# A GRU's 128 serial steps: the candidate's input share turned once in 16 steps, its bias carried in by a product, a first scan of 8 elements

## The chip, the cores and the metric

The kernel runs on the 8 cores of one Trainium2 chip. Each core takes two of the 16 batch rows, and the cores exchange nothing. The time is the device time of the slowest core in microseconds (us), as the median over runs.

## The reference, cut

Four stages follow each other, each added to its input: an attention layer with a mask, a second attention layer with a modulated norm, a transformer block with a feed-forward part, and a recurrence. The change touches the last one alone:

```python
def cell(h, x):
    gi = x @ W_ih + b_ih
    gh = h @ W_hh + b_hh
    i_r, i_z, i_n = jnp.split(gi, 3, axis=-1)
    h_r, h_z, h_n = jnp.split(gh, 3, axis=-1)
    r = sigmoid(i_r + h_r)
    z = sigmoid(i_z + h_z)
    n = tanh(i_n + r * h_n)
    h_new = (1.0 - z) * n + z * h
    return (h_new, h_new)
xs = jnp.swapaxes(inputs, 0, 1)          # 128 time steps, 16 rows of 256 features
_, hs = jax.lax.scan(cell, cond_2048, xs)
x = x + jnp.swapaxes(hs, 0, 1)
```

Everything is in 32-bit floats. The bias `b_hh` of the candidate stands inside the product with r, so it can't be added to the input share.

## The kernel before

Every engine runs one straight list of instructions, and semaphores order them across engines. The recurrence is the last part of each list (`gru_tensor`, `gru_scalar`, `gru_vector`), and its 128 steps depend on each other.

**Layouts.** The 256 units of each gate lie in four groups of 64 columns, and group j stands in the 32 partitions from 32j (`QUADS = 4`, `SLAB = 32`, `UNITS = 64`). The gates' sums are in this "rows" form in PSUM: of each 32 partitions, two hold the two batch rows. A VectorE transpose of 32 x 32 blocks brings them to a "columns" form, with the units along the partitions and four columns (`COLS`, two halves of the units by two batch rows). The state is kept in columns, as the stationary operand of the next step's products.

**The input's share.** It is worked out for 16 steps at a time (a block, `STEPS = 16`, `BLOCKS = 8`) by `block_share` on TensorE and `take_block` on VectorE, which adds the biases and writes `m.gi`. In steps 1 to 8 of a block TensorE works on the next block, two products a step, and VectorE takes them up in steps 10 and 11. For each step `inject(t)` (L1659) then brings two of its rows into PSUM, one step ahead, by products with a 128-column slice of an identity matrix as the stationary operand: one call for r's bank, one for z's bank, whose second 64 columns get the candidate's share.

**One step on each engine.**
- TensorE: `gates(t)` waits for the state and makes 24 calls (L1664) with a two-column stationary operand: 8 for r, 8 for the hidden share of the candidate, 8 for z. Each call is in the trace as two products, each with a weight load. Ahead of z's it waits for `ni_turned`. Then `block_share` in 8 of 16 steps, then `inject(t + 1)`.
- VectorE: transpose of the candidate's input share (L1759), of r (L1764), of the hidden share (L1766), the first scan (L1769), the transpose of z (L1771), the second scan (L1774), which makes the new state.
- ScalarE: sigmoid of r (L1719), sigmoid of z (L1721), tanh (L1723).

The scans do multiply and add along neighbouring elements, `state = a[i] * state + b[i]`. The first has triples: (0, 1, r) times the running value plus (hidden share, bias, input share), which ends in `(h_n + bias) * r + i_n`. `s.thirds` holds the summands, `s.rz` the factors. The second scan has the triples (0, -1, z) and (n, h, n), which ends in `z * (h - n) + n`, up to the order of its terms.

At step 113 TensorE also issues the products of the final residual (L1683), behind that step's shares. `gru_set_up` fills constants earlier, in the stage ahead of the feed-forward part.

Of the kernel before, what the change touches and what calls it, by code (L numbers as in the profile page):

```python
# [11 lines left out]
P = 128  # L12
# [4 lines left out]
KT = D // P  # L17
# [1594 lines left out]
class Recurrence:  # L1612
# [5 lines left out]
    def __init__(self, m, sem):  # L1618
        w = Space(m.cond_w)
        self.states = w.take((N + 2) * STRIDE)  # L1620
        self.r_cols, self.z_rows = w.take(UNITS), w.take(UNITS)
        self.thirds = w.take(3 * UNITS)
        self.rz = w.take(3 * COLS)
        self.z3 = w.take(3 * UNITS)
        self.npre = w.take(3 * COLS)
        self.res = w.take(B * D)
        self.gi = m.gi[:].rearrange("p c (g f) -> p c g f", g=4)
        names = ("cleared first bias block_ps gi injected r_ps h_ps z_ps ni_turned r_turned z_rows n_and_z r_and_hidden npre state "
                 "back_ps copied copied_too stored").split()
        (self.cleared, self.set_s, self.bias_s, self.block_ps, self.gi_s, self.injected, self.r_ps, self.h_ps, self.z_ps, self.ni_turned,  # L1630
         self.r_turned, self.z_rows_s, self.nz_s, self.pair_s, self.npre_s, self.state_s, self.back_ps, self.copied, self.copied_too,
         self.stored) = [sem("gru_" + n) for n in names]
        self.triples = lambda t: self.states[:, STRIDE * (t + 1):STRIDE * (t + 1) + 3 * COLS]
        self.triple = lambda t: self.triples(t).rearrange("p (c s) -> p c s", s=3)
        self.bank = lambda g, t: m.ps[:, g + t % 2, 0:UNITS]


def gru_tensor(nc, pe, m, s, feed):
    w_quads = m.w_hh[:].rearrange("p k (g j f) -> p k j g f", g=3, j=QUADS)
    w_r, w_z, w_h = w_quads[:, :, :, 0], w_quads[:, :, :, 1], w_quads[:, :, :, 2]  # L1640
    w_in = m.w_ih[:].rearrange("p k (g j f) -> p k j g f", g=3, j=QUADS)

# [9 lines left out]

    def inject(t):
# [62 lines left out]
def gru_scalar(nc, act, m, s):  # L1716
    for t in range(N):
        act.wait_ge(s.r_turned, t + 1)
        nc.scalar.activation(s.rz.rearrange("p (c s) -> p c s", s=3)[:, :, 2], s.r_cols[:, 0:COLS], ACT.Sigmoid).then_inc(s.pair_s, 1)  # L1719
# [3 lines left out]
        nc.scalar.activation(s.triple(t)[:, :, 0:3:2], s.npre.rearrange("p (c s) -> p c s", s=3)[:, :, 2:3].broadcast_to([P, COLS, 2]),  # L1723
# [18 lines left out]
def gru_vector(nc, dve, m, s):  # L1742
    v = nc.vector
    spread = lambda x: x.rearrange("p (c k) -> p k c", k=KT)
    z_cols = s.z3.rearrange("p (c k s) -> p k c s", k=KT, s=3)[:, :, :, 2]
    third = lambda i: s.thirds.rearrange("p (c k s) -> p k c s", k=KT, s=3)[:, :, :, i]

    def take_block(c, part):

        dve.wait_ge(s.block_ps, 2 * (c + 1))  # L1750
        v.tensor_tensor(m.gi[:, c, (0, 2 * UNITS)[part]:(UNITS, 4 * UNITS)[part]], m.ps[:, s.GI + c % 2, s.PARTS[part]],  # L1751
                        m.gi_bias[:, 0, s.PARTS[part]], ALU.add).then_inc(s.gi_s, 1)
# [71 lines left out]
```

## Time and profile before

| What | us |
|---|---|
| median of three runs | 460.15 |
| the three runs | 460.15, 457.5, 463.52 |
| profiled execution: span of its slowest core, core 3 | 454.7 |
| its own time | not among the three runs; the median is 5.45 above its span |
| spans of its eight cores | 441.8 to 454.7 |
| core 3: TensorE busy / VectorE / ScalarE / GpSimd | 398.5 / 268.9 / 152.6 / 33.0 |
| core 3: first gates of the recurrence; last second scan | 226.52; 449.88 |

Times in the trace run from the first instruction of the core. TensorE is PE in the rows, its weight loads PEld, VectorE DVE, ScalarE ACT, GpSimd POOL. A product's end in the trace is modelled, and products overlap. An idle time in brackets is that of the engine ahead of the instruction, with the engine and line that ended it.

### The profile page before, as it was taken

To read this page: it belongs to the slowest core of one execution; us is meant where nothing else is said; L and a number is where in the kernel's file an instruction comes from. 1 tells how busy PE (TensorE), PEld (TensorE's weight loads), DVE (VectorE), ACT (ScalarE), POOL (GpSimd) and SP (SyncE) were. 2 spreads that over 40 slices of the span, in tenths; PEclk is the share of its full clock that TensorE was granted. 3 is DMA by queue.
4 is the path that set the end of the run, shared out by engine and by line. 5 is a ranking of instruction groups with operands and counts; after the bars stand their busy time and mean duration, and the time that the engine had idled before them with its cause. 6 is when DMAs were issued, how large, how long until landed. Compare 5 with 4: busy or idle time off the path is not lost.

```text
span 454.7 us, 18588 instructions; the slowest of 8 cores (441.8 to 454.7 us)
## 1 busy us (share of the span) xinstructions
PE 398.5 (88%) x8342; PEld 306.9 (67%) x8342; DVE 268.9 (59%) x975; ACT 152.6 (34%) x627; POOL 33.0 (7%) x45
## 2 busy tenths in 40 slices
PE   6999998457699999988899898988989889898886
PEld 2567654223387999978877776767767777676765
DVE  5235633634435323423288787787878878787774
ACT  2212445127522323242433333333333333333332
POOL 6100000540002000201000000000000000000000
PEclk8556999688999999999999999999999999999998
DMA  5997000930000000000000000000000000000000
GB/s 124 273 253 221 4 1 10 406 138 1 0 2 1 0 1 2 0 2 1 2 3 5 4 4 3 5 5 4 4 4 4 5 4 4 5 4 3 5 4 25
DMA packets 9315, 17.61 MB, mean 39 GB/s; under 512 B 2963, under 2 KB 7443, under 8 KB 8980
## 3 DMA queue, kind: packets, MB, share of 16 engines
q1 hardware_dynamic: 8804, 16.24, 11.7%
q8 instruction: 65, 1.06, 1.0%
q10 hardware_dynamic: 432, 0.20, 0.2%
q14 instruction: 14, 0.11, 0.1%
HBM read 16.17 MB, written 0.26 MB: 36 GB/s over the span
## 4 chain that ended last, share of the span: by engine, by line
PE 38%; DVE 26%; issue 7%; POOL 0%; ACT 0%; POOLq 0%; DVEq 0%
PE ps L1664 15%; PE ps L1269 6%; DVE cond_w L1766 6%; DVE cond_w L1771 6%; DVE cond_w L1764 6%; DVE cond_w L1774 4%; PE ps L1659 4%; DVE cond_w L1769 4%; PE ps L1273 3%; PE ps L1316 2%; PE ps L1647 1%; PE ps L1283 1%; PE ps L1304 1%; PE ps L1489 1%; PE ps L1498 1%
## 5 line engine op out<-in xcount | busy, mean ns | idle before, releaser
L1664 PE MATMUL ps<-w_hh,cond_w 128*2 128x64 f32 x6144 | 109.3, 219 | 22.2 <-DVE cond_w L1774 17.4
L1664 PEld LDWEIGHTS ps<-w_hh,cond_w 128*2 128x2 f32 x6144 | 85.4, 85 | 46.5 <-DVE cond_w L1774 46.2
L1659 PE MATMUL ps<-gi,window 128*128 128x64 f32 (+1 forms) x512 | 91.1, 300 | 0.7 <-DVE gi L1751 0.7
L1659 PEld LDWEIGHTS ps<-gi,window 128*128 128x128 f32 x512 | 66.7, 190 | 17.3 <-issue 6.5
L1719 ACT ACTIVATE cond_w<-cond_w 128x4 f32<-128x4 f32 x128 | 26.6, 208 | 136.5 <-DVE cond_w L1764 136.5
L1764 DVE STREAM_TRANSPOSE cond_w<-ps 128x64 f32<-128x64 f32 x128 | 32.3, 252 | 35.4 <-PE ps L1664 35.3
L1759 DVE STREAM_TRANSPOSE cond_w<-ps 128x64 f32<-128x64 f32 x128 | 37.1, 290 | 2.5 <-PE ps L1659 0.9
L1766 DVE STREAM_TRANSPOSE cond_w<-ps 128x64 f32<-128x64 f32 x128 | 38.1, 298 | 0.0
L1771 DVE STREAM_TRANSPOSE cond_w<-cond_w 128x64 f32<-128x64 f32 x128 | 37.6, 294 | 0.0
L884 DVE TENSOR_REDUCE work<-ps 128x2 f32<-128x512 f32 x32 | 20.7, 688 | 18.9 <-PE ps L376 18.8
L1723 ACT ACTIVATE cond_w<-cond_w 128x8 f32<-128x8 f32 x128 | 26.8, 209 | 13.0
L1269 PE MATMUL ps<-work,big 128*128 128x128 f32 x256 | 30.2, 275 | 0.6 <-DVE work L1393 0.6
L1269 PEld LDWEIGHTS ps<-work,big 128*128 128x128 f32 x256 | 29.4, 192 | 0.9 <-DVE work L1393 0.8
L376 PE MATMUL ps<-big 32*128 32x256 f32 x128 | 29.2, 549 | 0.9 <-DVE work L884 0.8
L1721 ACT ACTIVATE cond_w<-ps 128x64 f32<-128x64 f32 x128 | 28.7, 225 | 0.0
L692 ACT ACTIVATE big<-ps 128x512 f32<-128x512 f32 x32 | 17.4, 595 | 27.9 <-PE ps L412 27.9
L1769 DVE TENSOR_TENSOR_SCAN cond_w<-cond_w 128x12 f32<-128x12 f32 x128 | 23.4, 183 | 4.4
L1774 DVE TENSOR_TENSOR_SCAN cond_w<-cond_w 128x12 f32<-128x12 f32 x128 | 23.4, 183 | 4.4
L376 PEld LDWEIGHTS ps<-big 32*128 32x128 f32 x128 | 20.0, 262 | 8.1 <-issue 3.2
L412 PE MATMUL ps<-big 32*128 32x256 f32 x128 | 20.7, 430 | 1.1 <-ACT big L692 1.1
L1348 ACT ACTIVATE work<-ps,cols 128x128 f32<-128x128 f32 x32 | 11.3, 366 | 26.2 <-DVE cols L1411 26.2
L1647 PE MATMUL ps<-w_ih,x3T 128*32 128x64 f32 (+1 forms) x256 | 19.7, 246 | 0.5 <-DVE x3T L1571 0.5
(187 smaller groups left out, 441.6 us busy)
## 6 DMA issues: line engine op xcount, KB each, us to landing
big<-in_L_cond_qkv_w SPq DMA_DIRECT2D x1, 6144.0 KB, 18.7
ring<-in_L_cond_out_w SPq DMA_DIRECT2D x1, 2048.0 KB, 11.8
ring<-in_L_cond_ffn_w SPq DMA_DIRECT2D x2, 1024.0 KB, 14.4
cond_w<-in_L_cond_ada_w SPq DMA_DIRECT2D x1, 1536.0 KB, 9.9
w_qkv<-in_L_cond_W_qkv SPq DMA_DIRECT2D x1, 768.0 KB, 9.1
w_ih<-in_L_cond_W_ih SPq DMA_DIRECT2D x1, 768.0 KB, 12.3
w_hh<-in_L_cond_W_hh SPq DMA_DIRECT2D x4, 192.0 KB, 8.1
cond_w<-in_L_cond_W_emb SPq DMA_DIRECT2D x1, 512.0 KB, 6.1
```

The costliest lines, as they stand in the source:

```text
L376: mm = nc.tensor.matmul(bank(A_BANKS[n % RING0], q * D, (q + 1) * D), q1[group(j), b, s, q * P:(q + 1) * P], kk[group(j), b, s, v], start= ...
L1269: mm = nc.tensor.matmul(bank(at, h * P, (h + 1) * P), s.wqkv[:, k, part, (4 * g + h) * P:(4 * g + h + 1) * P], s.x1T[:, k], start=(k == 0) ...
L1659: mm = nc.tensor.matmul(m.ps[:, g + t % 2, 0:s.gi[:, c, f].free_size()], m.window[:, B * at:B * at + P], s.gi[:, c, f], start=True, stop=F ...
L1664: return nc.tensor.matmul(m.ps[SLAB * j:SLAB * j + B, g + t % 2, 0:w.free_size()], state, w, tile_position=(0, SLAB * j), skip_group_check ...
L1721: nc.scalar.activation(s.z_rows, s.bank(s.Z, t), ACT.Sigmoid).then_inc(s.z_rows_s, 1)
L1723: nc.scalar.activation(s.triple(t)[:, :, 0:3:2], s.npre.rearrange("p (c s) -> p c s", s=3)[:, :, 2:3].broadcast_to([P, COLS, 2]), ACT.Tanh ...
L1759: v.transpose(third(2), m.ps[:, s.Z + t % 2, UNITS:2 * UNITS]).then_inc(s.ni_turned, 1)
L1764: v.transpose(spread(s.r_cols), s.bank(s.R, t)).then_inc(s.r_turned, 1)
L1766: v.transpose(third(0), s.bank(s.HID, t)).then_inc(s.pair_s, 1)
L1769: v.tensor_tensor_scan(s.npre, s.rz, s.thirds[:, 0:3 * COLS], 0.0, ALU.mult, ALU.add).then_inc(s.npre_s, 1)
L1771: v.transpose(z_cols, s.z_rows).then_inc(s.nz_s, 1)
L1774: v.tensor_tensor_scan(s.states[:, STRIDE * (t + 2) - 1:STRIDE * (t + 2) - 1 + 3 * COLS], s.z3[:, 0:3 * COLS], s.triples(t), 0.0, ALU.mult ...
```

## The change

The candidate's input share leaves z's bank. `turn_inputs` transposes it for a whole block at once, straight from `m.gi`, in step 12 of the block ahead (and once before the first step), into every second slot of `s.sums`. A step's first scan then reads 8 neighbouring elements there: pairs of (hidden share, input share), with (0, r) as factors. The hidden bias is brought into the hidden share's bank by a product, as the input shares are. `inject` no longer uses a 128-column stationary operand: for each of three banks it makes four calls, one for each group of 32 partitions, with a two-column slice of the identity, 12 calls a step for 2. All 24 calls of `gates` now add to what is in the bank. The semaphores `injected` and `ni_turned` and both their waits go; `in_turned` is new, waited for at a block's first step. The transpose of r is written without gaps and its sigmoid picks out the four columns. The transpose of the hidden share writes every fourth element instead of every sixth. In the set-up a transpose of the bias and two small fills go.

```diff
 def inject(t):
     c, at = divmod(t, STEPS)
     if at == 0:
         pe.wait_ge(s.gi_s, 2 * (c + 1))
-    for g, f in ((s.R, slice(0, 1)), (s.Z, slice(2, 4))):
-        mm = nc.tensor.matmul(m.ps[:, g + t % 2, 0:s.gi[:, c, f].free_size()], m.window[:, B * at:B * at + P],
-                              s.gi[:, c, f], start=True, stop=False, skip_group_check=True)
-    mm.then_inc(s.injected, 1)
+    for g, rows in ((s.R, s.gi[:, c, 0]), (s.HID, hidden_bias), (s.Z, s.gi[:, c, 1])):
+        for j in range(QUADS):
+            product(g, t, j, m.ident[:, SLAB * j + B * at:SLAB * j + B * at + B], rows, start=True, stop=False)
...
 def gates(t):
...
-            if g == s.Z:
-                pe.wait_ge(s.ni_turned, t + 1)
             for k in range(KT):
                 for j in range(QUADS):
-                    mm = product(g, t, j, state[:, k, :, 1], w_g[:, k, j], start=(g == s.HID and k == 0), stop=(k == KT - 1))
+                    mm = product(g, t, j, state[:, k, :, 1], w_g[:, k, j], start=False, stop=(k == KT - 1))
...
+    def turn_inputs(c):
+        dve.wait_ge(s.gi_s, 2 * (c + 1))
+        v.transpose(s.slots(s.sums_at(STEPS * c), 1), m.gi[:, c, 2 * UNITS:3 * UNITS]).then_inc(s.in_turned, 1)
...
+    turn_inputs(0)
     for t in range(N):
-        dve.wait_ge(s.injected, t + 1)
-        v.transpose(third(2), m.ps[:, s.Z + t % 2, UNITS:2 * UNITS]).then_inc(s.ni_turned, 1)
         c, at = divmod(t, STEPS)
         if c + 1 < BLOCKS and 10 <= at <= 11:
             take_block(c + 1, at - 10)
+        if c + 1 < BLOCKS and at == 12:
+            turn_inputs(c + 1)
         dve.wait_ge(s.r_ps, t + 1)
-        v.transpose(spread(s.r_cols), s.bank(s.R, t)).then_inc(s.r_turned, 1)
+        v.transpose(s.r_cols, s.bank(s.R, t)).then_inc(s.r_turned, 1)
         dve.wait_ge(s.h_ps, t + 1)
-        v.transpose(third(0), s.bank(s.HID, t)).then_inc(s.pair_s, 1)
+        v.transpose(s.slots(s.sums_at(t), 0), s.bank(s.HID, t)).then_inc(s.pair_s, 1)
+        if at == 0:
+            dve.wait_ge(s.in_turned, c + 1)
         dve.wait_ge(s.pair_s, 2 * (t + 1))
-        v.tensor_tensor_scan(s.npre, s.rz, s.thirds[:, 0:3 * COLS], 0.0, ALU.mult, ALU.add).then_inc(s.npre_s, 1)
+        v.tensor_tensor_scan(s.npre, s.rz, s.sums[:, s.sums_at(t):s.sums_at(t) + 2 * COLS], 0.0, ALU.mult, ALU.add).then_inc(s.npre_s, 1)
```

with `s.sums_at(t) = 2 * UNITS * (t // STEPS % 2) + 2 * COLS * (t % STEPS)`, the place of step t's pairs, and `s.slots(at, i)` the i-th element of each pair from there.

## Rows read from the trace of the kernel before

**Rows 1.** The page's chain that ended last, shares of the span by line

```profile
PE ps L1664 15%; PE ps L1269 6%; DVE cond_w L1766 6%; DVE cond_w L1771 6%; DVE cond_w L1764 6%; DVE cond_w L1774 4%; PE ps L1659 4%; DVE cond_w L1769 4%; PE ps L1273 3%; PE ps L1316 2%; PE ps L1647 1%; PE ps L1283 1%; PE ps L1304 1%; PE ps L1489 1%; PE ps L1498 1%
```

**Rows 2.** Busy time by stretch, core 3: from:to, length, engines (instructions), clock, DMA

```profile
260.00:290.00 30.00, 27.17 (x960) 21.75 (x948) 23.96 (x106) 10.08 (x51) 0.00 (x0) 1.00 0.02 5
```

**Rows 3.** One step in order of time: start, length, engine, line, [idle before]

```profile
304.93 0.85 PE L1664 MATMUL ps<-w_hh,cond_w 128*2 128x64 f32 x48 [0.24 <-DVE cond_w L1774]
305.40 0.25 DVE L1764 STREAM_TRANSPOSE cond_w<-ps 128x64 f32<-128x64 f32 x1 [0.33 <-PE ps L1664]
305.62 0.30 DVE L1766 STREAM_TRANSPOSE cond_w<-ps 128x64 f32<-128x64 f32 x1
305.69 0.21 ACT L1719 ACTIVATE cond_w<-cond_w 128x4 f32<-128x4 f32 x1 [1.05 <-DVE cond_w L1764]
...
305.71 0.71 PE L1659 MATMUL ps<-gi,window 128*128 128x64 f32 x4
305.85 0.23 ACT L1721 ACTIVATE cond_w<-ps 128x64 f32<-128x64 f32 x1
305.96 0.18 DVE L1769 TENSOR_TENSOR_SCAN cond_w<-cond_w 128x12 f32<-128x12 f32 x1
306.10 0.29 DVE L1771 STREAM_TRANSPOSE cond_w<-cond_w 128x64 f32<-128x64 f32 x1
306.17 0.21 ACT L1723 ACTIVATE cond_w<-cond_w 128x8 f32<-128x8 f32 x1
306.43 0.18 DVE L1774 TENSOR_TENSOR_SCAN cond_w<-cond_w 128x12 f32<-128x12 f32 x1
306.53 0.28 DVE L1759 STREAM_TRANSPOSE cond_w<-ps 128x64 f32<-128x64 f32 x1
...
306.67 0.85 PE L1664 MATMUL ps<-w_hh,cond_w 128*2 128x64 f32 x48 [0.25 <-DVE cond_w L1774]
```

**Rows 4.** Line L1774 alone: minimum, median, maximum ns, first and last start

```profile
L1774 DVE TENSOR_TENSOR_SCAN cond_w<-cond_w x128: 182/183/184, 228.0 to 449.9; 128x12 f32<-128x12 f32 x128
```

**Rows 5.** VectorE by line and shape: count, busy us, mean ns, idle before

```profile
L1766 DVE STREAM_TRANSPOSE cond_w<-ps 128x64 f32<-128x64 f32 x128 | 38.1, 298 | 0.0
...
L1759 DVE STREAM_TRANSPOSE cond_w<-ps 128x64 f32<-128x64 f32 x128 | 37.1, 290 | 2.5 <-PE ps L1659 0.9
...
L1764 DVE STREAM_TRANSPOSE cond_w<-ps 128x64 f32<-128x64 f32 x128 | 32.3, 252 | 35.4 <-PE ps L1664 35.3
...
L1769 DVE TENSOR_TENSOR_SCAN cond_w<-cond_w 128x12 f32<-128x12 f32 x128 | 23.4, 183 | 4.4
...
L205 DVE STREAM_TRANSPOSE work<-ps 128x384 f32<-128x384 f32 x1 | 0.6, 582 | 2.4 <-PE ps L196 2.4
...
L205 DVE STREAM_TRANSPOSE work<-ps 128x128 f32<-128x128 f32 x1 | 0.3, 318 | 0.9 <-PE ps L196 0.9
```

**Rows 6.** In order of time, ahead of the first step

```profile
225.34 0.42 DVE L1751 TENSOR_TENSOR gi<-ps,gi_bias 128x64 f32<-128x64 f32 x2 [1.14 <-PE ps L1647]
...
225.90 0.68 PE L1659 MATMUL ps<-gi,window 128*128 128x64 f32 x4 [0.70 <-DVE gi L1751]
...
226.52 0.87 PE L1664 MATMUL ps<-w_hh,cond_w 128*2 128x64 f32 x48
```

**Rows 7.** The page's costliest groups, the recurrent products

```profile
L1664 PE MATMUL ps<-w_hh,cond_w 128*2 128x64 f32 x6144 | 109.3, 219 | 22.2 <-DVE cond_w L1774 17.4
```

**Rows 8.** In order of time, the step with the residual's products

```profile
424.69 1.11 PE L1683 MATMUL ps<-window,x3T 128*128 128x128 f32 x8
...
424.87 0.18 DVE L1774 TENSOR_TENSOR_SCAN cond_w<-cond_w 128x12 f32<-128x12 f32 x1
...
425.73 0.85 PE L1664 MATMUL ps<-w_hh,cond_w 128*2 128x64 f32 x48
```

**Rows 9.** The page's DMA queues, the one of TensorE's instructions

```profile
q8 instruction: 65, 1.06, 1.0%
```

**Rows 10.** Busy time by stretch, core 0, as in rows 2

```profile
100.00:104.00 4.00, 1.87 (x14) 0.85 (x14) 1.78 (x5) 2.70 (x12) 0.00 (x0) 1.00 0.00 0
```

More of the change, by code:

```diff
@@ L1621, in __init__ @@
         self.r_cols, self.z_rows = w.take(UNITS), w.take(UNITS)
-        self.thirds = w.take(3 * UNITS)
-        self.rz = w.take(3 * COLS)
+        self.sums = w.take(3 * 2 * UNITS)
         self.z3 = w.take(3 * UNITS)
-        self.npre = w.take(3 * COLS)
+        self.rz = w.take(2 * COLS)
+        self.npre = w.take(2 * COLS)
         self.res = w.take(B * D)
         self.gi = m.gi[:].rearrange("p c (g f) -> p c g f", g=4)
-        names = ("cleared first bias block_ps gi injected r_ps h_ps z_ps ni_turned r_turned z_rows n_and_z r_and_hidden npre state "
+        names = ("cleared first bias block_ps gi in_turned r_ps h_ps z_ps r_turned z_rows n_and_z r_and_hidden npre state "
                  "back_ps copied copied_too stored").split()
-        (self.cleared, self.set_s, self.bias_s, self.block_ps, self.gi_s, self.injected, self.r_ps, self.h_ps, self.z_ps, self.ni_turned,
+        (self.cleared, self.set_s, self.bias_s, self.block_ps, self.gi_s, self.in_turned, self.r_ps, self.h_ps, self.z_ps,
          self.r_turned, self.z_rows_s, self.nz_s, self.pair_s, self.npre_s, self.state_s, self.back_ps, self.copied, self.copied_too,
          self.stored) = [sem("gru_" + n) for n in names]
+        self.triple = lambda t: self.states[:, STRIDE * (t + 1):STRIDE * (t + 1) + 3 * COLS].rearrange("p (c s) -> p c s", s=3)
         self.triples = lambda t: self.states[:, STRIDE * (t + 1):STRIDE * (t + 1) + 3 * COLS]
-        self.triple = lambda t: self.triples(t).rearrange("p (c s) -> p c s", s=3)
         self.bank = lambda g, t: m.ps[:, g + t % 2, 0:UNITS]
+        self.turned_cols = lambda cols: cols.rearrange("p (k c) -> p c k", k=KT)[:, 0:B]
+        self.sums_at = lambda t: 2 * UNITS * (t // STEPS % 2) + 2 * COLS * (t % STEPS)
+        self.slots = lambda at, i: self.sums[:, at:at + 2 * UNITS].rearrange("p (c k s) -> p k c s", k=KT, s=2)[:, :, :, i]
 def gru_tensor(nc, pe, m, s, feed):
@@ L1641, in gru_tensor @@
     w_in = m.w_ih[:].rearrange("p k (g j f) -> p k j g f", g=3, j=QUADS)
+    hidden_bias = m.gi_bias[:, 1, 2 * UNITS:3 * UNITS]
     def block_share(c, part, k, quads=range(QUADS)):
@@ L1651, in block_share, with product @@
             mm.then_inc(s.block_ps, 1)
+    def product(g, t, j, state, w, **flags):
+        return nc.tensor.matmul(m.ps[SLAB * j:SLAB * j + B, g + t % 2, 0:UNITS], state, w,
+                                tile_position=(0, SLAB * j), skip_group_check=True, **flags)
     def inject(t):
@@ L1718, in gru_scalar @@
         act.wait_ge(s.r_turned, t + 1)
-        nc.scalar.activation(s.rz.rearrange("p (c s) -> p c s", s=3)[:, :, 2], s.r_cols[:, 0:COLS], ACT.Sigmoid).then_inc(s.pair_s, 1)
+        nc.scalar.activation(s.rz.rearrange("p (b k s) -> p b k s", k=KT, s=2)[:, :, :, 1], s.turned_cols(s.r_cols),
+                             ACT.Sigmoid).then_inc(s.pair_s, 1)
         act.wait_ge(s.z_ps, t + 1)
@@ L1731, in gru_set_up @@
     v.memset(s.rz, 0.0)
-    v.memset(s.z3, 0.0).then_inc(s.cleared, 1)
+    v.memset(s.z3, 0.0)
     v.memset(s.states[:, 0:2 * STRIDE], 0.0).then_inc(s.cleared, 1)
-    dve.wait_ge(s.cleared, 2)
+    dve.wait_ge(s.cleared, 1)
     dve.wait_ge(m.gru_loaded, 16 * GRU_LOADS)
-    v.memset(s.rz.rearrange("p (c s) -> p c s", s=3)[:, :, 1], 1.0)
-    v.transpose(s.thirds.rearrange("p (c k s) -> p k c s", k=KT, s=3)[:, :, :, 1], m.gi_bias[:, 1, 2 * UNITS:3 * UNITS])
     v.memset(s.z3[:, 0:3 * COLS].rearrange("p (c s) -> p c s", s=3)[:, :, 1], -1.0)
@@ L1743, in gru_vector @@
     v = nc.vector
-    spread = lambda x: x.rearrange("p (c k) -> p k c", k=KT)
     z_cols = s.z3.rearrange("p (c k s) -> p k c s", k=KT, s=3)[:, :, :, 2]
-    third = lambda i: s.thirds.rearrange("p (c k s) -> p k c s", k=KT, s=3)[:, :, :, i]
     def take_block(c, part):
         dve.wait_ge(s.block_ps, 2 * (c + 1))
-        v.tensor_tensor(m.gi[:, c, (0, 2 * UNITS)[part]:(UNITS, 4 * UNITS)[part]], m.ps[:, s.GI + c % 2, s.PARTS[part]],
+        v.tensor_tensor(m.gi[:, c, s.PARTS[part]], m.ps[:, s.GI + c % 2, s.PARTS[part]],
                         m.gi_bias[:, 0, s.PARTS[part]], ALU.add).then_inc(s.gi_s, 1)
+    def turn_inputs(c):
+        dve.wait_ge(s.gi_s, 2 * (c + 1))
+        v.transpose(s.slots(s.sums_at(STEPS * c), 1), m.gi[:, c, 2 * UNITS:3 * UNITS]).then_inc(s.in_turned, 1)
     dve.wait_ge(s.bias_s, 1)
```

5 lines of the change are left out of this document (1 added, 4 removed).

## The prediction, made before the change was run

> **What bounds the kernel now.** I read the chain that ended last first, by line [rows 1]: the recurrent products of L1664 are its largest line (15%), and the four small VectorE lines of the step (L1764, L1766, L1771, L1774) follow, so the recurrence is a large part of the end and its 128 steps are serial. The table by stretches [rows 2] then shows that in this stage no engine is full in a useful sense: TensorE is busy 27.17 of 30 us, VectorE 23.96, ScalarE 10.08, at a granted clock of 1.00. Busy shares cannot say which of these waits counts, so the third view is one step in order of time [rows 3], and the whole prediction rests on it. From one set of recurrent products (304.93) to the next (306.67) it takes 1.74 us, and the scan of L1774 stands 128 times between 228.0 and 449.9 [rows 4], 1.747 us apart on average: the step shown is the usual one.
>
> What is to be seen in it is that three chains leave the products and only one is late everywhere. I follow the update gate z back from the next step. The products start at 306.67, 0.06 after the second scan (L1774, 306.43 + 0.18). That scan starts 0.04 after the transpose of z (L1771, 306.10 + 0.29 = 306.39), while the tanh (L1723) ended at 306.38: both are near, the transpose is the later. The transpose of z starts 0.02 after the sigmoid of z ends (L1721, 305.85 + 0.23 = 306.08). And that sigmoid starts 0.07 after the last of the 48 products (304.93 + 0.85 = 305.78). So:
>
> products 0.85, lag 0.07, sigmoid 0.23, lag 0.02, transpose 0.29, lag 0.04, scan 0.18, lag 0.06: together 1.74 us.
>
> That is the whole step, with nothing left over. The reset gate and the candidate run beside it: transpose of r (L1764), sigmoid of r (L1719), transpose of the hidden share (L1766), first scan (L1769), tanh (L1723). They could only come into the sum if the transpose of z were held by the first scan, which stands ahead of it on VectorE, rather than by the sigmoid of z. The scan ends at 306.14 and the transpose starts at 306.10, 0.04 before that. VectorE can start an instruction earlier than this: L1759 at 306.53 starts 0.08 before its predecessor ends (306.61), with nothing else to wait for [rows 3]. So the first scan has about 0.04 us of room, and the sigmoid of z is what ends the wait.
>
> **The change part by part.** Durations come from the profiled execution, span 454.7 us on its slowest core; the median of the runs is 460.15 (457.5 to 463.52), 5.45 above that span. I take changes from the trace as differences and apply them to the median.
>
> *The transpose that goes* (L1759, one per step). It runs at 306.53 to 306.81, after the second scan and before the products of r are ready (the transpose of r came at 305.40 of its own step, so the next is due at 307.14). It covers nothing and delays nothing: 0. TensorE's wait for it, ahead of the z products, goes too. By the step shown it was satisfied before those products came up (32 of 48 products after 306.67, about 0.57 us by 0.85 for 48, so at 307.24). 0. In its place one transpose in 16 steps stands on VectorE at the thirteenth step of a block, in the same hole (306.61 to 307.14, 0.53 us, against 0.29): behind it waits only the transpose of r. 0. The wait for the share at a block's first step is met four steps before. 0.
>
> *The first scan* has 8 elements for 12 (183 ns, [rows 5]). Its saving lies between 0 and 61 ns (a third); off the chain: 0. *The transpose of the hidden share* now writes every fourth element instead of every sixth. Contiguous transposes of L205 take 318 ns for 128 elements and 582 for 384, 1.03 ns an element, so 252 for 64; L1764 at every second element takes 252 too, and L1766 at every sixth 298. The new one lies between; I take 275, in the middle, and off the chain it is worth 0. *The transpose of r* is made contiguous: 252 already is the contiguous time, 0; *its sigmoid* still handles 4 elements a partition, 0.
>
> *The products that carry the shares in.* Now two calls with a full 128-column stationary operand, 4 TensorE products in the trace (each call is two), 0.71 us from 305.71. After: 12 calls with two columns, 24 products, shaped like those of L1664, at most 0.85/48 x 24 = 0.43 us. They are issued behind the gates' products and done by about 306.14, where the next gates start at 306.67. What hides them is TensorE's wait for the second scan, from 305.78 to 306.67; they would cost only beyond 0.89 us. The hidden bias joins the same way and its first product no longer starts the bank, which takes no instruction away. 0 in a step.
>
> In two places this work does stand on the path. Ahead of the first step TensorE goes from 225.90 to 226.52 through the shares before the gates start [rows 6]: 0.62 us, after between 0.43 and 0.21 (the next product need not wait for the tail of the last, and one product with its tail is 0.219 long [rows 7]), a gain of 0.2 to 0.4, I take 0.3. The transpose of the first block's share is put behind L1751 there and is done some 0.3 us later, long before r is read. At step 113 the products of the residual (L1683) follow the shares, and the gates start at 425.73 though their scan ended at 425.05 [rows 8]: TensorE itself is late. With 0.43 for 0.71 the residual moves up by up to 0.28: I take 0.2. In the set-up a transpose of the bias and two short memsets go, in the stage ahead, where TensorE is the busy engine: 0.
>
> Sum: 127 steps x 0 - 0.3 - 0.2 = -0.5 us; 460.15 - 0.5 = **459.6 us**.
>
> **The rivals.**
>
> *Faster, VectorE's order.* If the transpose of z is after all held by the first scan, a shorter hidden transpose and scan bring it forward, but only until the sigmoid of z holds it: it starts 0.02 after that [rows 3], so at most 0.02 x 128 = 2.6 us, 457.0. For it: the transpose of z overlaps its predecessor as L1766 does L1764 (0.03). Against: the 0.08 of L1759. 0.03.
>
> *Faster, the switch of shape.* TensorE changes twice a step between the full stationary operand and the four column groups, after the change never. The start of the gates lags VectorE by 0.06, where ScalarE lags it by 0.03 (306.14 to 306.17): if the switch is in that difference, 0.03 x 128 = 3.8 us, 455.8. Against: TensorE had been idle 0.25 us there and could have switched in it. The Trainium skill, TensorEngine Tiling (Array Packing), section Key Properties, says that a change of tiling mode drains the engine; by that rule two drains a step go, one of them hidden behind the gates. 0.03.
>
> *Slower, the supply of TensorE's instructions.* A step has 52 products now, each with its weight load: 104 instructions, and 112 in the eight steps of a block that also compute the next block. After: 144 (152). The fastest that the trace shows sustained is 112 in 1.74 us, 15.5 ns each; in bursts, 96 within 0.85 us, under 9 ns [rows 3]. The change needs 12.1 ns. If sustained supply stops between, every ns above 12.1 costs 0.144 x 127 = 18 us; at 15.5 ns it would be 2.23 us a step and 522 us; halfway, 490. The instruction queue speaks the same way but milder: 65 packets of 16 KB, 1.0% of 16 engines' span, 1.1 us each [rows 9], against 3.1 us in which the new step uses one up (4.3 now). Against it: the burst. 0.05. The Trainium skill, Runtime: NRT & Kernel Launch, section Instruction fetch mechanics, has fetch hidden because the sequencer needs some 20 cycles for an instruction, and Advanced Engine Details and Errata, Clock Domains, gives that sequencer 1.2 GHz. An estimate from the two pages is 16.7 ns, 2.4 us a step and 544 us; the trace disagrees, as 112 instructions already pass in 1.74 us.
>
> *Slower, the clock.* TensorE would be busy some 70% of a step (0.85 + 0.43 and a tail, of 1.74) instead of 90%. If the granted clock fell to 1.2 GHz, the gates would take up to 0.85 longer, up to 108 us, some 560. Against: core 0 held 1.00 where TensorE was busy 1.87 of 4 us [rows 10]. 0.03.
>
> *Slower, the hidden transpose.* A write at every fourth element could be worse than at every sixth. It decides from 0.04 us on, 340 ns; the neighbours on both sides take 252 and 298. Twice 298 would give +0.26 a step, 492. 0.02.
>
> **How the numbers follow.** The forecast has the rest, 0.84, with the scatter of the three runs shown, -2.7 and +3.4 about 459.6: 457 to 463. Widened to most of the two faster rivals it is **456.5 to 463**. Outside are the three slower rivals (0.10) and a few hundredths of the rest. Two per cent, 9.2 us, is about what a measurement of this kernel can tell from no change. Faster by that: no case reaches it but an unforeseen one, 0.02. Slower: the three slower rivals, less their mild ends, 0.09. Within: 0.89.
>
> **What would show it.** Right: the step stays at 1.74 us with the same eight terms; TensorE's idle time ahead of the gates grows from 0.25 to about 0.5 us; VectorE loses the 37 us of L1759 [rows 5] and the time stays. The hidden transpose reads 252 to 298 ns, and the transpose of z still starts 0.02 behind its sigmoid. Wrong: a z transpose that moves up, a shorter lag from second scan to gates, products spread out over more than 0.85 us or gaps inside them (supply), a granted clock below 1.00 after 226 us.

## The result: slower by 9 per cent, and the profile after

The changed kernel takes 502.14 us (median of four runs, 497.03 to 507.09), the kernel before, on the same chip, 458.82 (four runs, 455.31 to 463.52). The ratio is 1.0895, with a 95% interval of 1.0792 to 1.0999. Some executions of any kernel here run longer, with a lower granted clock on some cores, and the ratios leave these out while the medians have them, so a ratio can differ from the quotient of two medians. The forecast of 459.6 was missed by 42.5 us, and the upper end of its range, 463, by 39.

The loss lies in the recurrence. The scan that makes the new state (L1774 before, L1782 now) stands 128 times; from its first start to its last the kernel before takes 221.8 to 222.0 us on all eight cores, 221.9 on the slowest [rows 4]. The two rows are the same line of the kernel after on its slowest core and on its quickest (minimum, median, maximum ns, first and last start).

```profile
L1782 DVE TENSOR_TENSOR_SCAN cond_w<-cond_w x128: 182/183/184, 219.5 to 491.7; 128x12 f32<-128x12 f32 x128
...
L1782 DVE TENSOR_TENSOR_SCAN cond_w<-cond_w x128: 182/183/184, 212.8 to 477.1; 128x12 f32<-128x12 f32 x128
```

They say 272.2 and 264.3 us; the median of the eight cores is 270.8, 49 above before. The step went from 1.747 to 2.143 us on the slowest cores (272.2/127). What is left between 49 and the 43 of the medians lies ahead of the recurrence: the first scan came at 228.0 on the slowest core before [rows 4] and at 219.5 here, and it varies by core (215.2 to 228.0 before, 212.8 to 219.5 here).

The page of the kernel after says as much in its own way: the queue that carries TensorE's instructions, the chain that ended last by engine, and the recurrent products (of before: [rows 7, 9]). The last row is the chain by engine on the page of before.

```profile
span 496.6 us, 23594 instructions; the slowest of 8 cores (482.1 to 496.6 us)
...
q8 instruction: 85, 1.39, 1.2%
...
PE 37%; DVE 21%; issue 16%; ACT 2%; POOL 0%; DVEq 0%; POOLq 0%
...
L1660 PE MATMUL ps<-w_hh,cond_w 128*2 128x64 f32 x6144 | 124.1, 223 | 70.7 <-DVE cond_w L1782 47.0
...
PE 38%; DVE 26%; issue 7%; POOL 0%; ACT 0%; POOLq 0%; DVEq 0%
```

"Issue" on the chain is time in which an engine waited for nothing that the profile shows: 16% of 496.6 us, for 7% of 454.7 before. A single product is as long as before (223 ns, 219 in [rows 7]), but the idle time ahead of the products has grown from 22.2 to 70.7 us. Of it 47.0 is the wait for the scan, for 17.4 before (with the shorter shares TensorE is ready sooner, 0.54 us ahead of the gates for 0.25), and most of the rest is new.

The next view is the kernel after in order of time, with the start of the first step, then a step in which TensorE never stops (319.64 to 321.38, called undisturbed below) and a late one (331.41 on); the columns are those of [rows 3].

```profile
217.65 0.29 PE L1660 MATMUL ps<-gi,window 128*2 128x64 f32 x8 [0.69 <-DVE gi L1751]
...
217.98 0.85 PE L1660 MATMUL ps<-w_hh,cond_w 128*2 128x64 f32 x48
...
319.64 0.85 PE L1660 MATMUL ps<-w_hh,cond_w 128*2 128x64 f32 x48 [0.54 <-DVE cond_w L1782]
...
320.56 0.22 ACT L1725 ACTIVATE cond_w<-ps 128x64 f32<-128x64 f32 x1
...
320.81 0.29 DVE L1779 STREAM_TRANSPOSE cond_w<-cond_w 128x64 f32<-128x64 f32 x1
...
321.14 0.18 DVE L1782 TENSOR_TENSOR_SCAN cond_w<-cond_w 128x12 f32<-128x12 f32 x1
...
321.38 0.55 PE L1660 MATMUL ps<-w_hh,cond_w 128*2 128x64 f32 x25 [0.55 <-DVE cond_w L1782]
...
322.20 0.46 PE L1660 MATMUL ps<-w_hh,cond_w 128*2 128x64 f32 x20 [0.27 <-issue]
...
325.93 0.78 PE L1660 MATMUL ps<-w_hh,cond_w 128*2 128x64 f32 x42 [0.27 <-issue]
...
329.38 0.22 PE L1660 MATMUL ps<-gi,window 128*2 128x64 f32 x2 [0.70 <-issue]
...
331.41 0.67 PE L1660 MATMUL ps<-w_hh,cond_w 128*2 128x64 f32 x33 [0.41 <-DVE cond_w L1782]
...
333.11 0.35 PE L1660 MATMUL ps<-w_hh,cond_w 128*2 128x64 f32 x12 [1.04 <-issue]
...
333.57 0.22 ACT L1725 ACTIVATE cond_w<-ps 128x64 f32<-128x64 f32 x1 [1.20 <-PE ps L1660]
...
333.82 0.29 DVE L1779 STREAM_TRANSPOSE cond_w<-cond_w 128x64 f32<-128x64 f32 x1 [1.22 <-ACT cond_w L1725]
...
334.15 0.18 DVE L1782 TENSOR_TENSOR_SCAN cond_w<-cond_w 128x12 f32<-128x12 f32 x1
```

The undisturbed step is the old one, 1.74 us with the same eight terms. In the late step the state is there and its first 33 products run, but then TensorE stands for 1.04 us in the middle of a run of products that have no semaphore wait between them, and sigmoid, transpose and scan follow 1.2 us late. Of the 127 steps on this core 49 take 1.73 to 1.76 us, 74 over 1.80, and the longest 3.22.

The resumes after such stops (322.20, 325.93, 329.38, 333.11) are what to look at. The table by stretches is cut at them (and at two earlier ones): from:to, length, then busy time and, as x, the instructions of TensorE's products and of its weight loads, and behind the other engines the granted clock.

```profile
315.00:318.47 3.47, 2.18 (x128) 1.81 (x129) 1.84 (x8) 0.80 (x4) 0.00 (x0) 1.00 0.02 5
318.47:322.19 3.72, 2.37 (x128) 1.81 (x128) 1.87 (x8) 0.97 (x6) 0.00 (x0) 1.00 0.02 4
322.19:325.92 3.73, 2.42 (x128) 1.86 (x128) 2.00 (x9) 1.18 (x6) 0.00 (x0) 1.00 0.02 4
325.92:329.38 3.46, 2.35 (x128) 1.98 (x129) 2.28 (x10) 1.19 (x6) 0.00 (x0) 1.00 0.02 5
329.38:333.11 3.73, 2.28 (x129) 1.91 (x129) 1.84 (x8) 0.80 (x4) 0.00 (x0) 1.00 0.02 4
```

From one resume to the next TensorE runs 128 products and 128 weight loads (an instruction at a border is counted on one side or the other): 256 instructions, whatever step they belong to, and it takes 3.62 us on average. The DMA view holds the other half: first one such stretch, 329.38 to 333.11, in 40 slices of 0.093 us (a packet is booked in the slice in which it starts), then the instruction queue over 230 to 490 us.

```profile
GB/s 0 0 0 0 0 0 0 0 0 0 0 176 0 0 0 0 0 0 0 0 0 0 0 0 0 0 0 0 0 0 0 0 0 0 0 0 0 0 0 0
...
q8 instruction: 1, 0.02, 1.9%
...
q8 instruction: 70, 1.15, 1.9%
```

One packet of 16 KB (1.15 MB by 70) belongs to each stretch, one every 3.71 us (260/70). It starts in the twelfth slice, 1.03 to 1.12 us after TensorE resumed, takes 1.13 us (1.9% of 16 engines' 3.73 us), and the next 256 instructions begin some 1.5 us after its end. The whole cycle is over three times the packet's time.

The waits over the whole execution put a sum on it: engine and line, what it waited for, us in total, times, longest.

```profile
PEld ps L1660 <- DVE cond_w L1782: 66.1, 101, 0.8
...
PEld ps L1660 <- issue: 60.8, 65, 1.5
...
PE ps L1660 <- issue: 47.3, 58, 1.3
```

TensorE's products stood 58 times, 47.3 us together, for nothing but their own instructions. The recurrence is 50.3 us longer than [rows 4] on these two cores. The two sums need not be equal: the stop that ended at 329.38, for one, stood partly beside the wait for the scan that started at 329.12.

### The profile page after: what moved, and what is told of

Read it like the earlier page. It is cut to its first block, busy times and chain, and to the rows that moved or that the text cites. A ratio compares the mean times of both kernels' runs of the same rounds, so it can differ in the third digit from the quotient of the medians.

```text
span 496.6 us, 23594 instructions; the slowest of 8 cores (482.1 to 496.6 us)
## 1 busy us (share of the span) xinstructions
PE 367.1 (74%) x10902; PEld 287.4 (58%) x10902; DVE 242.0 (49%) x853; ACT 152.1 (31%) x627; POOL 33.0 (7%) x45
## 4 chain that ended last, share of the span: by engine, by line
PE 37%; DVE 21%; issue 16%; ACT 2%; POOL 0%; DVEq 0%; POOLq 0%
PE ps L1660 21%; PE ps L1269 6%; DVE cond_w L1779 5%; DVE cond_w L1772 5%; DVE cond_w L1782 4%; DVE cond_w L1770 3%; DVE cond_w L1777 3%; PE ps L1273 3%; PE ps L1316 2%; PE ps L1283 1%; PE ps L1304 1%; ACT cond_w L1725 1%; PE ps L1489 1%; PE ps L1498 1%; PE ps L1653 1%
## 5 line engine op out<-in xcount | busy, mean ns | idle before, releaser
L1660 PE MATMUL ps<-w_hh,cond_w 128*2 128x64 f32 x6144 | 124.1, 223 | 70.7 <-DVE cond_w L1782 47.0
L1660 PEld LDWEIGHTS ps<-w_hh,cond_w 128*2 128x2 f32 x6144 | 92.8, 86 | 98.0 <-DVE cond_w L1782 66.1
L1660 PE MATMUL ps<-gi,window 128*2 128x64 f32 x2048 | 83.3, 221 | 17.4 <-issue 16.7
L1770 DVE STREAM_TRANSPOSE cond_w<-ps 128x64 f32<-128x64 f32 x128 | 32.0, 250 | 85.3 <-PE ps L1660 85.3
L1660 PEld LDWEIGHTS ps<-gi,window 128*2 128x2 f32 x2048 | 55.2, 85 | 20.9 <-issue 20.7
L1660 PE MATMUL ps<-gi_bias,window 128*2 128x64 f32 x1024 | 50.0, 221 | 7.4 <-issue 7.3
L1772 DVE STREAM_TRANSPOSE cond_w<-ps 128x64 f32<-128x64 f32 x128 | 38.6, 301 | 11.0 <-PE ps L1660 10.8
L1660 PEld LDWEIGHTS ps<-gi_bias,window 128*2 128x2 f32 x1024 | 27.7, 86 | 8.9 <-issue 8.9
L1782 DVE TENSOR_TENSOR_SCAN cond_w<-cond_w 128x12 f32<-128x12 f32 x128 | 23.4, 183 | 4.7
L1777 DVE TENSOR_TENSOR_SCAN cond_w<-cond_w 128x8 f32<-128x8 f32 x128 | 22.4, 175 | 5.0
L1653 PE MATMUL ps<-w_ih,x3T 128*32 128x64 f32 (+1 forms) x256 | 21.8, 246 | 1.8 <-issue 1.3
```

Of the source, the lines that this page charges most:

```text
L1653: mm = nc.tensor.matmul(m.ps[SLAB * j:SLAB * (j + 1), s.GI + c % 2, s.PARTS[part]], m.x3T[:, k, SLAB * c:SLAB * (c + 1)], w_in[:, k, j, ga ...
L1770: v.transpose(s.r_cols, s.bank(s.R, t)).then_inc(s.r_turned, 1)
L1772: v.transpose(s.slots(s.sums_at(t), 0), s.bank(s.HID, t)).then_inc(s.pair_s, 1)
L1777: v.tensor_tensor_scan(s.npre, s.rz, s.sums[:, s.sums_at(t):s.sums_at(t) + 2 * COLS], 0.0, ALU.mult, ALU.add).then_inc(s.npre_s, 1)
L1782: v.tensor_tensor_scan(s.states[:, STRIDE * (t + 2) - 1:STRIDE * (t + 2) - 1 + 3 * COLS], s.z3[:, 0:3 * COLS], s.triples(t), 0.0, ALU.mult ...
```

## The experiments

Two theories were compared. *Supply*: TensorE is given its instructions a page of 256 at a time, and the change has more of them a step than arrive in 1.74 us. *Array time and the rest*: the short products, the fuller hidden bank, the new transposes or the clock make the step longer by what they do. The length of the recurrence, first to last scan, is the sharper measure, since it was 222 us on every core before. By their times alone, the intervals of wide_shares, one_bank_by_four and before_four_long reach from about 1 or below to over 1.02, and it is the recurrence that tells them apart. The last column but one is worked out as instructions x 127 steps x 14.3 ns, a rate chosen to fit the rows that have more than 130.

| Kernel | TensorE instructions a step | Recurrence, us: median (eight cores) | at 14.3 ns each | Time, us (ratio to before) |
|---|---|---|---|---|
| before | 107.5 | 221.9 (221.8 to 222.0) | 195 | 458.82 |
| no_bias_product | 107.5 | 222.1 (221.9 to 222.3) | 195 | 458.09 (0.9978) |
| wide_shares | 111.5 | 224.4 (224.2 to 224.7) | 202 | 460.81 (1.015) |
| wide_shares_again | 111.5 | 224.3 (224.2 to 224.7) | 202 | 462.48 |
| one_bank_by_four | 123.5 | 225.3 (223.7 to 228.7) | 224 | 461.89 (1.0131) |
| before_four_long | 123.5 | 232.0 (229.9 to 232.7) | 224 | 468.07 (1.0248) |
| two_banks_by_four | 135.5 | 244.9 (244.1 to 246.9) | 246 | 477.45 (1.0593) |
| after | 147.5 | 270.8 (264.3 to 272.2) | 268 | 502.14 (1.0895) |
| before_ten_short | 147.5 | 268.4 (266.7 to 271.3) | 268 | 507.15 (1.1207) |
| after_twelve_more | 195.5 | 352.0 (347.1 to 354.4) | 355 | 588.95 (1.2983) |

Instructions are products and weight loads as the trace counts them, with the 8 of the next block's share averaged over the steps. The ratios of the experiments go by the kernel before in the same comparison: 457.31 us (seven runs) for wide_shares, two_banks_by_four and the two built on before, 458.69 (17 runs) for the other four.

**The change with wide calls.** Each of the three shares comes in by one call with a 128-column stationary operand; all else is as after.

```diff
-            for j in range(QUADS):
-                product(g, t, j, m.ident[:, SLAB * j + B * at:SLAB * j + B * at + B], rows, start=True, stop=False)
+            nc.tensor.matmul(m.ps[:, g + t % 2, 0:UNITS], m.window[:, B * at:B * at + P], rows, start=True, stop=False,
+                             skip_group_check=True)
```

> All of the change stays except the shape of the shares' products: each of the three shares (r, hidden bias, z) comes in by one call with a 128-column stationary operand, 3 calls a step for 12. TensorE's instructions a step: 96 + 12, and 3.5 on average for the next block, 111.5 for 147.5 in the changed kernel. Supply theory: TensorE stops at every 256th instruction until the next 16 KB of its list have come, which takes 3.4 to 4.1 us from one such stop to the next (mean 3.72), 14.5 ns an instruction; 111.5 need 1.62 us, less than the 1.74 of the chain through z, so the step goes back to 1.74 us and the time to that of the kernel before, about 459 us (455 to 463). Rival, VectorE: if the new layouts of transposes and scan cost the time, it stays near 502. Rival, bias and banks: if adding on top of a bias brought in by a product slows the gates, it stays well above 459, as that is still done.

Measured: 460.81 us, ratio 1.015 (0.9851 to 1.0449), recurrence 224.4. Some 46 of the 49 us are gone with the 36 instructions, though the new layout, the transposes, the bias product and the scan are all still there. The loss goes with the twelve short calls; whether by their number or by something else in them, the next runs tell.

**Two of three banks by short calls.** The shares of r and z come in by four calls each, the bias by one wide call.

```diff
-            for j in range(QUADS):
+            if g in (s.R, s.Z):
+                for j in range(QUADS):
...
+            else:
+                nc.tensor.matmul(m.ps[:, g + t % 2, 0:UNITS], m.window[:, B * at:B * at + P], rows, start=True, stop=False,
```

> The changed kernel with r's and z's shares by four two-column calls each and the hidden bias by one wide call: 9 calls a step, 96 + 36 + 3.5 = 135.5 instructions. Supply theory: 135.5 x 14.5 = 1.97 us a step, 0.23 over 1.74, times 127 = 29 us: about 488 us (480 to 496). A rival in which each of the twelve short calls costs the same would give 459 + 43 x 8/12 = 488 too, so this run tests the size, not the cause; a rival in which the bias in the hidden bank is what costs gives 459.

Measured: 477.45 us (475.69 to 480.07), ratio 1.0593 (1.046 to 1.0726), recurrence 244.9. The expectation was too high by 10 us. Some 6 of them are in the recurrence, 23 us longer instead of 29: the rate is nearer 14.3 ns an instruction than the 14.5 that it took (3.4 us over 127 steps). The rest lies outside: the kernel before was taken at 459 and ran at 457.31, and the medians are 20.1 apart. At 14.3 ns there is a threshold near 122 instructions a step (221.9 us / 127 / 14.3 ns), under which pages arrive in time. 13.5 above it cost 23 us, 25.5 cost 49.

**The kernel before with ten short products.** They multiply weights by an identity slice into columns of PSUM that nothing reads, and bring the instructions to the 147.5 of after; nothing else is changed.

```diff
+        for i in range(10):
+            j = i % QUADS
+            nc.tensor.matmul(m.ps[SLAB * j:SLAB * j + B, s.HID + t % 2, 256:256 + 64], m.ident[:, SLAB * j:SLAB * j + B],
+                             m.w_hh[:, 0, 0:64], start=True, stop=True, tile_position=(0, SLAB * j), skip_group_check=True)
```

> The kernel before with 10 calls a step added to the shares: two-column stationary operand, 64 columns moving, into columns of the hidden bank that nobody reads (extra work, the output is the same). Instructions 96 + 8 + 40 + 3.5 = 147.5, as in the changed kernel; nothing else of the change is in it. Supply theory: the step averages 2.14 us and the time is as after the change, about 502 us (495 to 510), with TensorE stopping at every 256th instruction. Rivals VectorE and banks: 459, since the products end inside TensorE's idle time.

Measured: 507.15 us (503.07 to 510.95), ratio 1.1207 (1.0937 to 1.1477), recurrence 268.4 against 270.8 of after. The time is above that of after all the same: here the first scan came at 229.3 on the slowest core, there at 219.5. Its TensorE in order of time stops in the same way, in the middle of the gates' products:

```profile
332.98 0.28 PE L1668 MATMUL ps<-w_hh,cond_w 128*2 128x64 f32 x5
333.70 0.78 PE L1668 MATMUL ps<-w_hh,cond_w 128*2 128x64 f32 x42 [0.44 <-issue]
```

The number of instructions makes the loss with no part of the change in it. These ten stand beside the wide calls of before, so part of the array time discussed next is in this run too.

**The kernel before with four long products.** The same array columns (4 x 160 for 10 x 64), in 16 more instructions instead of 40.

```diff
+        for i in range(4):
+            j = i % QUADS
+            nc.tensor.matmul(m.ps[SLAB * j:SLAB * j + B, s.HID + t % 2, 256:256 + 160], m.ident[:, SLAB * j:SLAB * j + B],
+                             m.w_hh[:, 0, 0:160], start=True, stop=True, tile_position=(0, SLAB * j), skip_group_check=True)
```

> The kernel before with 4 calls a step added that move 160 columns each: the same 640 columns as the ten short calls, in 16 instructions instead of 40, into the same unread columns. 96 + 8 + 16 + 3.5 = 123.5 instructions. Supply theory: 1.79 us a step on average, about 0.05 x 127 = 6 us over the kernel before, 465 us (458 to 472). Rival, array time: if it is the streaming of more columns through two-column operands that delays the gates, it costs as much as the ten short calls, near 502.

Measured: 468.07 us (458.58 to 472.71), ratio 1.0248 (0.991 to 1.0586), recurrence 232.0. Array time alone, which would have given about what the ten short ones gave, is out. But most of the 10 us are not the supply's either. In each of seven blocks the eight steps that also compute the next block's share take, where no stop falls into them, 1.81 to 1.83 us (the first four) and 1.91 to 1.94 (the last four) for 1.74. That is some 7.2 us on every core, at fixed places. Core 0 in order of time, a plain step and the first kind:

```profile
304.13 0.71 PE L1663 MATMUL ps<-gi,window 128*128 128x64 f32 x4
...
304.58 0.18 DVE L1778 TENSOR_TENSOR_SCAN cond_w<-cond_w 128x12 f32<-128x12 f32 x1
...
304.82 0.85 PE L1668 MATMUL ps<-w_hh,cond_w 128*2 128x64 f32 x48
...
305.97 0.71 PE L1663 MATMUL ps<-gi,window 128*128 128x64 f32 x4
...
306.32 0.18 DVE L1778 TENSOR_TENSOR_SCAN cond_w<-cond_w 128x12 f32<-128x12 f32 x1
...
306.61 0.87 PE L1668 MATMUL ps<-w_hh,cond_w 128*2 128x64 f32 x48
```

In the plain step the gates start 0.06 after the scan's end (304.76). In the other they start 0.11 after it (306.50), with no idle time ahead of them: the shares' products came up at 305.97 only and the gates follow at once behind them, 0.64 after that, where the plain step leaves them 0.69. There TensorE's own work sets the end. In the last four the shares come up 0.64 ahead of the gates too, and the gates start 0.23 after the scan's end (315.32, 315.96 and 315.73 on this core). What is left, 0.8 to 3.6 us by core, lies in late steps at other places, where TensorE also stops between the gates' products: at 317.73 on the slowest core its weight loads had waited 0.38 us for issue. So the supply gave some 3 us where 6 were expected and array time 7 that the expectation did not count, and that the time lies inside its range is luck.

**The bias product alone undone.** The block transpose of the input share stays; the bias is again in the scan's triples (12 elements), and r and z get two wide calls of 64 columns. The diff is cut: the layout of the triples and the first product of the hidden bank go back with it.

```diff
-        for g, rows in ((s.R, s.gi[:, c, 0]), (s.HID, hidden_bias), (s.Z, s.gi[:, c, 1])):
-            for j in range(QUADS):
-                product(g, t, j, m.ident[:, SLAB * j + B * at:SLAB * j + B * at + B], rows, start=True, stop=False)
+        for g, rows in ((s.R, s.gi[:, c, 0]), (s.Z, s.gi[:, c, 1])):
+            nc.tensor.matmul(m.ps[:, g + t % 2, 0:UNITS], m.window[:, B * at:B * at + P], rows, start=True, stop=False,
+                             skip_group_check=True)
...
-        v.tensor_tensor_scan(s.npre, s.rz, s.sums[:, s.sums_at(t):s.sums_at(t) + 2 * COLS], 0.0, ALU.mult, ALU.add).then_inc(s.npre_s, 1)
+        v.tensor_tensor_scan(s.npre, s.rz, s.sums[:, s.sums_at(t):s.sums_at(t) + 3 * COLS], 0.0, ALU.mult, ALU.add).then_inc(s.npre_s, 1)
```

> From the change only the block's transpose of the input share is kept: r's and z's shares come in by one wide call each (8 TensorE instructions, 64 columns moving), the hidden bias stays in the first scan's triples (12 elements), filled in once ahead of the steps. 96 + 8 + 3.5 = 107.5 instructions a step, as in the kernel before. It tests the part of the prediction that held VectorE's work off the path: the transpose that goes (37 us of busy time) is worth nothing, the step is 1.74 us and the time that of the kernel before within 1%. Rival: if VectorE's order did bind the step, up to 2.6 us faster or more. Supply theory: no stall beyond those of the kernel before.

Measured: 458.09 us (12 runs) against 458.69 (17 runs), ratio 0.9978 (0.9919 to 1.0038), recurrence 222.1. One transpose a step is gone from VectorE, and it is worth nothing: it was off the chain, as the prediction had it.

**The wide calls once more.** The kernel of the first experiment, beside the last one.

> The kernel of wide_shares once more, beside no_bias_product: it has 4 more instructions a step (111.5). Supply theory: in steps that also compute the next block there are 116, and 256 of them are used up in 3.84 us, within the 3.4 to 4.1 us that a page takes, so some pages come late: 2 to 4 us slower than no_bias_product, about 0.7%. If the supply had nothing to do with it, equal.

Measured: 462.48 us (450.72 to 465.97) against 458.69; there is no ratio for it. The recurrence is 224.3, 2.4 more than before and 2.2 more than with no_bias_product. The size was expected, but not the cause: the waits for issue are the same as before. First the kernel with wide calls (235 to 453 us), then the kernel before (230 to 448 us):

```profile
PEld ps L1669 <- issue: 5.6, 28, 0.2
```

```profile
PEld ps L1659 <- issue: 5.6, 28, 0.2
```

No product of either waits for issue, and packets come every 4.04 us (54 in 218) and 4.11 us (53 in 218). The late steps are the sixth to ninth of each of the seven blocks that also compute the next block's share, 1.79 to 1.82 us each, 28 steps in all; the rest are at 1.74 to 1.79 but for a few at the ends. That is some 28 x 0.06 = 1.7 us at fixed places, where a page's end would wander over the steps. It is array time, as with the long products: in such a step on core 0 the gates start at 229.23, 0.32 after the last of the shares' products came up (228.91) and 0.13 after their scan's end; in a plain one (234.59) it is 0.47 and 0.06. No run changes that alone. The step with the residual's products, 2.59 us for 2.37 before, adds 0.2.

**One bank by short calls.** z's share by four calls, r's and the bias by one wide call each: 123.5 instructions, as with the four long products, without their array time.

```diff
+            if g in (s.Z,):
+                for j in range(QUADS):
+                    product(g, t, j, m.ident[:, SLAB * j + B * at:SLAB * j + B * at + B], rows, start=True, stop=False)
+            else:
+                nc.tensor.matmul(m.ps[:, g + t % 2, 0:UNITS], m.window[:, B * at:B * at + P], rows, start=True, stop=False,
```

> The changed kernel with only z's share by four short calls, r's and the hidden bias by one wide call each: 96 + 24 + 3.5 = 123.5 instructions a step, as many as with four long calls added to the kernel before (1.82 us a step there). Supply theory: 1.82 us a step, 467 us (462 to 472). If each short call cost the same (43 us for 12), it would be 459 + 14 = 473.

Measured: 461.89 us (456.53 to 464.18), ratio 1.0131 (1.0002 to 1.026), recurrence 225.3, just under the expected range. 123.5 is just above the threshold: packets come every 3.65 us (60 in 219), and on the slowest core 7 of 127 steps are over 1.80 us, the one with the residual's products and six at wandering places. In one of the six (2.08 us) the gates' weight loads stop for 0.29 us in their middle, at 363.61, and the gates take 1.22 us instead of 0.85. With as many instructions the four long products made the recurrence 10.1 us longer and not 3.4, so some 7 of those are not supply. Nor is there a fixed price for a short call: four of them cost 3.4 us of the recurrence, eight 23 and twelve 49.

**The kernel after with twelve more short products.** They go into columns that nothing reads, as above.

```diff
+        for i in range(12):
+            j = i % QUADS
+            nc.tensor.matmul(m.ps[SLAB * j:SLAB * j + B, s.HID + t % 2, 256:256 + 64], m.ident[:, SLAB * j:SLAB * j + B],
+                             m.w_hh[:, 0, 0:64], start=True, stop=True, tile_position=(0, SLAB * j), skip_group_check=True)
```

> The changed kernel with 12 more short calls a step into unread columns: 96 + 96 + 3.5 = 195.5 instructions. Supply theory: 195.5 x 14.5 = 2.84 us a step, 1.10 over 1.74, times 127 = 140 us: about 598 us (585 to 610), a step proportional to the number of instructions. In TensorE's own time the 24 share calls end some 0.87 us after the transpose of r starts, ahead of the next gates (1.27), so by its array alone nothing is added to the 502 of the changed kernel.

Measured: 588.95 us (two runs), ratio 1.2983 (1.2903 to 1.3063), recurrence 352.0. Its waits (235 to 580 us) and its instruction queue over the same stretch:

```profile
PE ps L1660 <- issue: 85.5, 66, 1.9
...
PE ps L1670 <- issue: 34.6, 28, 1.7
```

```profile
q8 instruction: 95, 1.56, 1.8%
```

95 packets in 345 us are one every 3.63 us, as in after (3.71), though a step now has a third more instructions. The page cycle hardly moves, and the step follows from it: 195.5/256 x 3.63 = 2.77 us, where the trace has 352.0/127 = 2.77.

## Why the prediction was wrong, point by point

**The step that failed** is "The products that carry the shares in ... 0 in a step": they cost 0.40 us a step (2.143 for 1.747). It weighed the 24 products by the time that they take on the array, 0.43 us at most, and in the undisturbed step that still holds. What it gave away is the rival beside it, the supply of TensorE's instructions, which it described rightly, with the sign that then came (gaps inside the products), and put at 0.05. Its ground against was the burst, 96 instructions within 0.85 us [rows 3]. But 96 instructions fit into one page of 256, and a burst of them says nothing of the rate at which pages come. The packet, 1.1 us each [rows 9], against 3.1 us in which the new step uses a page up, it took for a mild sign only. But the packet is less than a third of the cycle: 1.0 us ahead of its start and 1.5 behind its end add some 2.5, so that a page came every 3.6 to 3.7 us. A page lasted 4.11 us before, so the kernel before had some 0.4 us of room and the change asked for 1.0. The rival's own formula holds: at the measured 14.3 ns, 2.2 above its 12.1, it gives 40 us more, some 499 for the measured 502. That its 15.5 was no limit but only the most that before had asked for, the prediction could not tell from that trace, and it let the doubt fall on the wrong side.

**What holds the step** was right: the chain through z. 49 steps have its 1.74 us, and without the twelve short calls the step is at 1.75 to 1.77 (222.1/127, 224.4/127).

**VectorE's work at 0** was right. These are its lines in the kernel after by shape, from 219 to 495 us (columns of [rows 5]).

```profile
L1772 DVE STREAM_TRANSPOSE cond_w<-ps 128x64 f32<-128x64 f32 x127 | 38.2, 301 | 11.0 <-PE ps L1660 10.8
L1779 DVE STREAM_TRANSPOSE cond_w<-cond_w 128x64 f32<-128x64 f32 x128 | 37.3, 291 | 17.7 <-ACT cond_w L1725 17.7
L1770 DVE STREAM_TRANSPOSE cond_w<-ps 128x64 f32<-128x64 f32 x127 | 31.8, 250 | 84.7 <-PE ps L1660 84.7
...
L1777 DVE TENSOR_TENSOR_SCAN cond_w<-cond_w 128x8 f32<-128x8 f32 x128 | 22.4, 175 | 5.0
```

The shorter scan saves 8 ns of 183, at the low end of the 0 to 61 allowed. The transpose of r is as long without gaps (250, 252 before). The hidden transpose reads 301 ns: the 275 taken was wrong, and so, by 3 ns, was the bound of 298. Neither reaches the chain, and no_bias_product, which drops the same transpose, has a ratio of 0.9978.

**The two places on the path.** Ahead of the first step the shares take 217.65 to 217.98, 0.33 us, for 0.62 in [rows 6]: a gain of 0.29, 0.3 predicted. At step 113 the gates started at 461.98 after a scan that ended at 461.41, 0.57 late for 0.68 in [rows 8]: 0.1 in place of 0.2.

**The other rivals.** The transpose of z starts 0.03 after its sigmoid's end (320.81 after 320.78), not earlier than before, so VectorE's order gives nothing. The lag from second scan to gates is 0.06 (321.32 to 321.38), though TensorE no longer switches shape: that rival gives nothing either. The hidden transpose stayed far under the 340 ns at which it would decide.

**The clock** did fall, and the prediction had held it at 1.00; it isn't the cause. Stretches of half a microsecond on the slowest core (the third number from the right is the granted clock; 1.00 is 2.4 GHz, 0.50 is 1.2), and below them three of 30 us:

```profile
276.50:277.00 0.50, 0.00 (x0) 0.00 (x0) 0.46 (x3) 0.21 (x1) 0.00 (x0) 1.00 0.00 0
277.00:277.50 0.50, 0.00 (x0) 0.00 (x0) 0.00 (x0) 0.00 (x0) 0.00 (x0) 1.00 0.00 0
277.50:278.00 0.50, 0.27 (x20) 0.27 (x24) 0.00 (x0) 0.00 (x0) 0.00 (x0) 1.00 0.00 0
278.00:278.50 0.50, 0.47 (x35) 0.28 (x20) 0.05 (x1) 0.31 (x2) 0.00 (x0) 0.91 0.00 0
278.50:279.00 0.50, 0.00 (x0) 0.00 (x0) 0.47 (x3) 0.01 (x1) 0.00 (x0) 0.50 0.15 33
...
280.00:310.00 30.00, 21.64 (x1080) 17.87 (x1072) 16.51 (x72) 8.20 (x44) 0.00 (x0) 0.91 0.02 5
310.00:340.00 30.00, 19.39 (x1045) 15.49 (x1030) 17.07 (x76) 8.64 (x45) 0.00 (x0) 1.00 0.02 4
340.00:370.00 30.00, 18.59 (x1036) 15.04 (x1040) 16.52 (x73) 8.34 (x42) 0.00 (x0) 1.00 0.02 5
```

TensorE stood for over a microsecond for a page (to 277.73), ran again, and then the clock went to 0.50, for some 7 us. The 30 us with most of that stretch hold 1080 products, more than the 1045 and 1036 at full clock, so the low clock shows no loss there. That the page lasts longer there and the stop is saved fits this, but was not tried. Of the eight cores, the recurrence takes 270.9 us at a mean clock of 0.99 (core 0) and 269.6 at 0.97 (core 2); before, at 1.00, it was 221.9.

## What to carry to other kernels

Count an engine's instructions, not only their time: in a stretch that repeats, divide the page (256 instructions here) by the instructions of a step and ask whether that many steps last longer than the page cycle, which a trace with stops shows and the packet's own time does not. A burst inside a step proves only what was there already. Where the engine has array time to spare, as here, one wide product for a bank is cheaper than four narrow ones, though each of the four is shorter.

## What the runs showed of the hardware that was not expected

TensorE is given its instructions in pages of 256, and over a long stretch a page every 3.6 to 3.7 us is the most that it got: 3.71 us at 147.5 instructions a step, 3.66 at 135.5 (65 packets in 238 us), 3.63 at 195.5. The Trainium skill, Runtime: NRT & Kernel Launch, section Instruction fetch mechanics, describes blocks of 16 KiB with 256 instructions, the next of them fetched while the current one runs, and calls the cost of crossing a block "mostly hidden". The trace agrees with the size of the block. It disagrees on the cost where a block would be used up in less than 3.6 us: the products stood up to 1.3 us at one crossing, 47.3 us in all, and here the measurement decides.

The hidden transpose, which writes every fourth 4-byte element, takes 301 ns, as long as at every sixth (298) and not between that and every second (252, [rows 5]). The Trainium skill, Advanced Engine Details and Errata, section Memory Cachelines, has lines of 16 bytes in SBUF and full speed from two hits on a line on. By that rule every second 4-byte element is free and every fourth is not. The trace agrees on both, though what every fourth pays is not one number: the block transpose of `turn_inputs`, which writes at every fourth too but reads from SBUF, takes 280 ns on average (eight of them, L1757).

Two things stay open: what fills the 1.0 us between a resume and the start of the next packet, and what the 1.5 us between the packet's end and its first instruction. No run here takes them apart.
